# Gated cross-attention with a mixture-of-experts FFN: probabilities of all woven batches turned by DMA, V projected later in the first stage, a shorter ring of rows

## The diff under test

PS gets a tile of its own, and H shrinks from 24 batches to 20; each is 4 KB a partition. DMA_FROM becomes START, so batches 16 to 23 too go by the DMA path. In the first stage V's projection of a batch and the low part of V move from the end of one iteration to the next one's start. The first split expert weights are stored, and the next f32 ones loaded, in iterations 2, 4, 6 and 8 rather than all in iteration 2. In the woven stage VectorE adds the biases of Q and K as the first operation of step 4 rather than the last before the gate.

```diff
--- before.py
+++ after.py
@@ -24,7 +24,7 @@
 
 ATT_UP = 16.0
 SEL = 6
-RING = 24
+RING = 20
 START = 16
 FIRST = -5
 HI, LO = 0, 1
@@ -167,8 +167,7 @@
         W3 = sb("W3", [P, 2, 2, FC, D], F16)
         parts = [W1, W2, W3]
         split = [nc.dram_tensor(f"w{i + 1}_split", [E, P, 2, D * F // P], F16).ap() for i in range(3)]
-        PS = raw[0][:, :, :].rearrange("p k f -> p (k f)").bitcast(F16).rearrange(
-            "p (b a h q) -> p b a h q", b=2, a=2, h=4)
+        PS = sb("PS", [P, 2, 2, 4, P], F16)
         pick = sb("pick", [P, 2, TILES, QE, 2, TOP], F16)
         sg = sb("sg", [P, 2, NT])
         U = sb("U", [P, 2, 2, FC, NT], F16)
@@ -194,7 +193,7 @@
         def PT_bank(n, c):
             return banks[1] if n >= START or c % 2 == 0 or (n, c) == (START - 1, 3) else banks[5]
 
-        DMA_FROM = START + E // 2
+        DMA_FROM = START
 
         def by_dma(n):
 
@@ -491,11 +490,11 @@
                 store(t - 2)
                 turn_att(t - 1)
                 load_x(t + 6)
+                if t in (2, 6):
+                    keep_split(t // 4, 0)
+                if t in (4, 8):
+                    load(t // 4 - 1, 1)
                 turn_qk(t + 2)
-                if t == 2:
-                    for m in range(2):
-                        keep_split(m, 0)
-                        load(m, 1)
 
             for u in range(0, UNITS, 2):
                 t = START + u // 2
@@ -572,7 +571,7 @@
                 if has(n):
                     pool.wait_ge(s_h_sb, n + 1)
                     if n >= RING:
-                        pool.wait_ge(s_x_ps, 16 * (4 * (n // GB - 3) + 3) + 2 * (n % GB) + 2)
+                        pool.wait_ge(s_x_ps, 16 * (4 * ((n - RING) // GB) + 3) + 2 * ((n - RING) % GB) + 2)
                     pool.tensor_copy(H[:, n % RING, HI, :], h32[:, :]).then_inc(s_h_hi, 1)
                     pool.wait_ge(s_h_hi, n + 1)
                     pool.tensor_tensor(H[:, n % RING, LO, :], h32[:, :], H[:, n % RING, HI, :],
@@ -972,6 +971,7 @@
                 turn_p(t - 1, 3)
                 scores(t, 1)
                 weigh_v(t - 1, 2)
+                project_v(t + 1)
                 turn_x(t + 3)
                 if t == 12:
                     turn_logits(0, t)
@@ -991,7 +991,8 @@
                 scores(t + 1, 0)
                 weigh_v(t, 1)
                 route_1(t - 3)
-                project_v(t + 2)
+                if t == START - 1:
+                    project_v(t + 2)
                 if t == FIRST + 2:
                     pe.wait_ge(s_small_in, SMALL_IN)
                     for k in range(K):
@@ -1124,8 +1125,6 @@
 
             def p_high(n, c):
                 if has(n) and by_dma(n):
-                    if turned(n, c) == 0:
-                        act.wait_ge(w_lo[0], E)
                     need(act, s_pT_in, 16 * (turned(n, c) - 1))
                     act.wait_ge(s_exp_done, 4 * n + c + 1)
                     high(PS[:, c % 2, HI, :, :], Pr[:, c % 2, :, :]).then_inc(s_ps_hi, 1)
@@ -1535,6 +1534,7 @@
             for t in range(FIRST, START):
                 chosen = FIRST_PIECES[t] if t in FIRST_PIECES else [()] * 4
                 p_low(t - 1, 2)
+                v_low(t)
                 for piece in chosen[0]:
                     routing(0, piece)
                 route_gate(t - 4)
@@ -1563,7 +1563,8 @@
                 bias_qk(t + 3)
                 h_moments(t - 2)
                 logits(t - 4)
-                v_low(t + 1)
+                if t == START - 1:
+                    v_low(t + 1)
                 for piece in chosen[3]:
                     routing(0, piece)
                 minima(t + 1, 0)
@@ -1605,6 +1606,8 @@
                 for f in range(FC):
                     s = 4 * (u % 2) + f
                     g, k = routed(t)
+                    if s == 4:
+                        bias_qk(t + 3)
                     if previous(u, f)[0] >= 1:
                         weighted(previous(u, f)[0] - 1, previous(u, f)[1])
                     if s == 0:
@@ -1627,8 +1630,6 @@
                     if s == (4 if by_dma(t - 1) else 3):
                         divide(t - 1)
                         att_out(t - 1)
-                    if s == 4:
-                        bias_qk(t + 3)
                     if s == 5:
                         logits(t - 4)
                         h_moments(t - 2)
```

## The program it belongs to

```python
# x, ctx: (64, 128, 256) f32; 16 heads of 16; 16 experts, DFF 512
def attention(query, key, value, Wq, bq, Wk, bk, Wv, bv, Wo, bo):
    q, k, v = (y @ W.T + b for y, W, b in ...)        # split in 16 heads
    q, k = rope(q), rope(k)
    w = softmax(q @ k.T / 4)                          # 128 x 128 for each head
    return merge(w @ v) @ Wo.T + bo

def ffn(h, rw1, rw2, w1, w2, w3):                     # router_w1, router_w2 shortened
    probs = softmax((silu(h @ rw1) @ rw2).T)          # over the 128 rows of a batch
    weights, rows = top_k(probs, ...)                 # for each expert
    weights = weights / (weights.sum(-1) + 1e-9)
    xe = h[rows]
    out = (silu(xe @ w1) * (xe @ w2)) @ w3
    return scatter_add(rows, out * weights)

x = x + tanh(g_xattn) * attention(layernorm(x), ctx, ctx, ...)
x = x + tanh(g_ffn) * ffn(layernorm(x), ...)
```

## The kernel as it stood

| | before |
|---|---|
| median of three executions | 2703.8 us |
| profiled execution, its own time | 2705.82 us |
| its span in the profile | 2704.0 us |
| mean granted TensorE clock | 0.988 |
| PE busy | 2591.5 us (96%) |
| PEld busy | 1729.1 us (64%) |
| DVE busy | 1886.5 us (70%) |
| ACT busy | 1577.3 us (58%) |
| POOL busy | 2081.3 us (77%) |
| DMA q1 (SyncE's), share of 16 engines | 53.7% |
| DMA q0 (indirect), share of 16 engines | 20.9% |
| low part of P from PSUM (L1342, woven up to batch 23) | 678 ns each |
| low part of P in SBUF (L1337, from batch 24 on) | 1051 ns each |

### One profiled run, no edit

How to read it: one execution, slowest core, us unless ns; L and a number is a source line. 1 busy time by engine, 2 the same in 40 slices (tenths; PEclk the granted TensorE clock), 3 DMA queues, 4 the chain that set the end, 5 groups by cost and what they waited for, 6 DMA issues and landing times. The chain is left out here.

```text
span 2704.0 us, 61282 instructions
## 1 busy us (share of the span) xinstructions
PE 2591.5 (96%) x20784; PEld 1729.1 (64%) x20784; DVE 1886.5 (70%) x3629; ACT 1577.3 (58%) x3610; POOL 2081.3 (77%) x1994
## 2 busy tenths in 40 slices
PE   6788999999999999999999999999999999999997
PEld 5675666666666666666666666666666666666664
DVE  5787888877777777777777777777777655555443
ACT  5787676665665565565565556556556544444442
POOL 5776888877878887887888788788788776676666
PEclk9888999999999999999999999999999999999999
DMA  5766888878878878787877887888888755555554
GB/s 139 160 135 154 218 208 208 217 152 179 179 156 188 169 162 183 167 175 170 175 173 164 189 171 160 183 167 169 174 165 182 167 137 127 125 125 127 125 125 90
DMA packets 627636, 442.21 MB, mean 164 GB/s; under 512 B 461440, under 2 KB 569984, under 8 KB 627328
## 3 DMA queue, kind: packets, MB, share of 16 engines
q1 hardware_dynamic: 553600, 371.15, 53.7%
q0 software_dynamic: 73728, 67.14, 20.9%
HBM read 228.43 MB, written 100.66 MB: 122 GB/s over the span
## 5 line engine op out<-in xcount | busy, mean ns | idle before, releaser
L45 PE MATMUL bank<-X,W 128*128 128x512 f16 x6144 | 1455.1, 379 | 1.5 <-ACT X L1093 1.5
L675 POOL DMA_INDIRECT out_dram<-Y,slot_row x512 | 822.4, 1606 | 177.0 <-issue 88.8
L45 PEld LDWEIGHTS bank<-X,W 128*128 128x128 f16 x6144 | 583.2, 98 | 544.0 <-issue 1.9
L664 POOL TENSOR_TENSOR U<-sg,U 128x512 f16<-128x512 f32 x512 | 650.3, 1270 | 344.1 <-ACT U L1093 341.8
L45 PE MATMUL bank<-W,U 128*128 128x256 f16 x6144 | 754.0, 272 | 3.3 <-DVE Y L1503 1.7
L45 PEld LDWEIGHTS bank<-W,U 128*128 128x128 f16 x6144 | 589.6, 98 | 99.4 <-DVE Y L1503 2.6
L1518 DVE SCALAR_TENSOR_TENSOR sg<-sg,bank 128x512 f32<-128x512 f32 x512 | 351.3, 686 | 414.7 <-ACT sg L1216 413.1
L1093 ACT ACTIVATE U<-sg 128x512 f16<-128x512 f32 x512 | 322.7, 630 | 532.3 <-DVE sg L1525 528.7
L1216 ACT ACTIVATE sg<-bank 128x512 f32<-128x512 f32 x512 | 305.7, 597 | 321.0 <-PE bank L45 317.9
L1503 DVE TENSOR_SCALAR Y<-bank,slots 128x256 f32<-128x256 f32 x512 | 245.9, 480 | 241.6 <-PE bank L45 240.0
L1093 ACT ACTIVATE X<-bank 128x512 f16<-128x512 f32 (+1 forms) x513 | 302.7, 596 | 186.5 <-PE bank L925 177.7
(11 more groups left out here) (125 smaller groups left out, 2620.8 us busy)
## 6 DMA issues: line engine op xcount, KB each, us to landing
W<-w_split SPq DMA_DIRECT2D x336, 512.0 KB, 6.1
w_raw<-in_w_dram SPq DMA_DIRECT2D x48, 512.0 KB, 5.1
w_split<-W SPq DMA_DIRECT2D x48, 512.0 KB, 3.6
x_in<-in_x_dram SPq DMA_DIRECT2D x64, 128.0 KB, 3.3
c_in<-in_ctx_dram SPq DMA_DIRECT2D x64, 128.0 KB
x_res<-in_x_dram SPq DMA_DIRECT2D x64, 128.0 KB
out_dram<-x SPq DMA_DIRECT2D x64, 128.0 KB, 2.7
out_dram<-Y,slot_row POOLq DMA_INDIRECT x512, 3.9
```

The lines of the kernel that those rows point to most:

```text
L45: mm = eng.matmul(out, stationary(a, k), moving(b, k), start=(first and n == 0), stop=(last and n == len(todo) - 1), skip_group_check=True)
L664: pool.tensor_tensor(U[:, u % 2, LO, f, :], sg[:, f % 2, :], U[:, u % 2, HI, f, :], ALU.subtract).then_inc(s_u_lo, 1)
L675: pool.indirect_dma_start(out=out_rows, out_offset=bass.IndirectOffsetOnAxis(ap=slot_row[:, u % 2, t:t + 1], axis=0), in_=Y[:, t, :], in_o ...
```

## Measured

Faster: a run takes 1.2% less time than it did.

The changed kernel takes 2671.72 us (median of four executions, 2668.66 to 2672.82) against 2703.37 us in the same session: ratio 0.9884, 95% interval 0.9868 to 0.9900, 31.7 us less.

The account below looks back on a forecast made before the run. The prediction took TensorE to set the pace in the woven stage. Its terms summed as 2703.8 - 19 - 6 - 5 = 2673.8 us; it predicted 2674 us, between 2657 and 2694 us 8 times in 10.

Parts of the forecast that it names:

- The biases first: Woven stage: adding Q and K's biases as the step's first operation ends most TensorE waits for that sum; 19 us.
- TensorE waits for that sum in 37 places: Woven stage: TensorE waits 22.8 us in all for the sum of Q, K and their biases, behind five other operations.
- VectorE is idle at the new place: Woven stage: as first of the step the sum falls into VectorE's idle time; operations behind come up to 0.7 us later.
- The turns of eight batches (16 to 23) by DMA in place of TensorE: Woven stage: TensorE has 128 matmuls less, worth 19.4 us at most, of which 6 us were counted as kept.
- the turns will be paid at the DMA engines: Units that load and store weights: DMA engines are already 0.85 busy, and 32 turns of 256 KB are added.
- VectorE's low part grows from 678 to 1051 ns: The eight newly DMA-turned batches: VectorE's low part takes 1.5 us a batch more, where VectorE is busy up to 45.51 of 50 us.
- In the woven stage TensorE sets the pace: Woven stage: TensorE is busy 48.07 to 49.39 of every 50 us; other engines count only where TensorE waits for them.
- The first stage: First stage: V's projection at its new place removes part of the 15.1 us of waits for V; 5 us.
- the ring: The ring of 20 frees each place before it is used again, so no wait comes from it.

## Afterwards

### Why the prediction was right, and where its terms were wrong

The time of 2671.7 us lies 2.3 us below the 2674 that were predicted. That it is so close is luck in part: two terms were too small and one too large, and the errors cancel. The main cause was named and shown: moving the sum of Q, K and their biases from behind five operations to the head of VectorE's step, the one edit in the kernel before, took 21.7 us of the 31.7 (2702.8 to 2681.1 us). The terms:

**The biases first, sized 19 us.** Right in mechanism. The step that TensorE waits for that sum in 37 places, and that VectorE is idle at the new place, held: from batch 24 on the whole change took 26.4 us in 38 batches, and this move alone 25.8; TensorE went from 49.39 to 50.00 busy us of 50 between 1150 and 1200 us, and VectorE's idle time before the weighted rows fell from 161.7 to 88.5 us between 600 and 2050 us. The wait rows (22.8 us) were no upper bound: with the move alone TensorE's idle time fell there by 16.4 us and its busy time, with the same matmuls, by 9.4. What was not foreseen: the operation also depends on GpSimd having read the former sum. In the first 16 units of expert work (batches 16 to 23), where there had been hardly any wait to save, VectorE stood 10.5 us in seven places at the head of the step, and the stretch grew by 3.0 us.

**The turns of eight batches (16 to 23) by DMA in place of TensorE, sized 6 us of 19.** Too large by the times and near the 4.3 us of the stretch, wrong in the reason. The step that the turns will be paid at the DMA engines, already 0.85 busy, failed. They did become full (a share of 1.00 over the stretch, 1.09 at most in 50 us), but with an eighth of the f32 weights loaded and the share back at 0.84 the stretch took 316.3 us against 316.1. The step "VectorE's low part grows from 678 to 1051 ns" was too large: in these batches its mean was 785 ns (24.3 us for 31 of them), some 0.4 us a batch and not 1.5. Turning these batches by TensorE again cost 4.3 us in the stretch and 0.7 us in the time. What hides the saving is that TensorE does not set the pace alone there, against the prediction's first sentence, "In the woven stage TensorE sets the pace": it was read from the busy share for two parts with different limits. TensorE was busy for 307.4 of 315.1 us in these units, and when 11.4 us of that went it waited 12.4 us more, above all for VectorE. VectorE splits the weights as well there and is busy for 40 to 45.5 us of 50 in the kernel before. With most of the low parts of the weights taken from it, in one execution each, the stretch fell from 316.1 to 300.7 us, and the distance between the two ways of turning rose from 4.3 to 8.7 us. TensorE is idle for 8.1 us even then, 5.0 us of it until ScalarE has read the router's product from the bank that both share; what would take that away stays open. So does a cost of 2.4 us in the same stretch that belongs neither to the biases, nor to V's place, nor to the turns.

**The first stage, sized 5 us.** Too small; two different gains were at work. V's new place alone gave 2.7 us (2703.25 to 2700.50, hardly clear of nothing): waits for V fell by 13 us and those for the probabilities and the exponentials rose by 15. The rest, some 6 us by difference, goes with the spread stores and loads (and the ring, which has no wait of its own in the trace): the longest wait for a turned h fell from 7.2 to 2.2 us. The prediction overlooked this part of the change. No run has it alone, so its size and which of the two it is stay open.

The sum came out because the biases (21.7 for 19) and the first stage (some 9 for 5) gave more than was counted, and the turns (0.7 for 6) less.

### What to carry to other kernels

A wait that recurs in every period on the pacing engine is worth more than a one-off removal of work: 0.7 us in each of 38 batches beat the removal of 18 us of matmuls in a stretch paced by another engine. Before moving an operation to the head of a step, look at all that it waits for, not only at who waits for it: here one such wait of 5.1 us for GpSimd became one of 4.5 us for TensorE, and a lower clock behind it. And read the pace for each stage by itself: a TensorE that is busy for 98% of a stretch (307.4 of 315.1 us) gave back 4.3 of some 18 us of work taken from it, with VectorE busy for 83%; the test is to lighten the suspected engine and look whether the other one speeds up.

### What the runs showed of the hardware

**Full DMA engines need not cost anything.** The share of the 16 engines rose from 0.83 to 1.00 over the first 16 units, with transposes of probabilities, weight loads, stores and indirect adds together. Taking a quarter of the bytes away (230 to 170 GB/s, share 0.84) changed none of TensorE's waits for x, Y and r_z there by more than 0.1 us, and the stretch took 316.3 us against 316.1.

**A halt of TensorE costs more than its length.** After 4.5 us without a matmul the granted clock stood at 0.50, the lower of its two levels (1.2 GHz), from 498 to 500 us, and at 0.72 between 500 and 501; six matmuls took 2.72 us in place of 1.46. After 3.2 us idle, in the kernel with TensorE's turns, it was 0.50 from 501 to 503 us; after 2.4 us idle, in the kernel before with the biases first, it stayed at 1.00.

**The same VectorE operation has several durations.** The low part of P from PSUM in the kernel before, then the low part of P and that of the weights in the changed kernel, 270 to 560 us (ns min/median/max):
```profile
L1342 DVE TENSOR_TENSOR PT<-bank,PT x28: 672/676/681, 274.5 to 559.3; 128x512 f16<-128x512 f32 x28
L1336 DVE TENSOR_TENSOR PS<-Pr,PS x28: 673/681/1537, 271.7 to 558.7; 128x512 f16<-128x512 f32 x28
L1317 DVE SCALAR_TENSOR_TENSOR W<-w_raw,W x39: 1207/1217/4319, 270.1 to 543.7; 128x1024 f16<-128x1024 f32 x39
```
With one operand in PSUM the low part of P took 672 to 681 ns each time. The other two read both operands in SBUF: the low part of P took 681 ns in the median and up to 1.5 us here, and 907 ns in the median between 800 and 1300 us of the kernel before; that of the weights took up to 4.3 us. The Trainium skill, "SBUF — State Buffer", section "SBUF: two separate sides", says that VectorE and GpSimd hold a shared pair of ports as a lock, so that an operation with two SBUF inputs can be blocked while a GpSimd operation that reads SBUF runs. The spread of the two, and the lack of one with an operand in PSUM, agree with that; no run of this case isolates it.
